# New engine orders, earlier first loads and setup work moved to ScalarE in a fused attention, scan and expert block

### What is the reference?

```python
x = x + attention(layernorm(x), ctx, seg)   # 16 heads, latent KV of 64, rotary part of 64
x = x + scan(layernorm(x))                  # conv of 4 taps, softplus dt, 8 heads, gate, RMS norm
x = x + experts(layernorm(x))               # 32 experts, top 8, silu(x w1) * (x v1), then w2

# attention: q_c = q W_dq; kv_c = kv W_kvc; q_nope = q_c W_uq; k_nope = kv_c W_uk; v = kv_c W_uv
# scores = (q_nope k_nope + rope(q_c W_qr) rope(kv_c W_kr)) * scale
# good = (k_ids <= seg) & (k_ids >= seg - 8);  out = softmax(where(good, scores, -1e30)) v W_o
# scan: z, xBC, dt = x W_in; xBC = silu(conv(xBC)); h = h exp(dt A) + dt B x; y = C h + D x
#       out = rms(y silu(z)) norm_w W_out
# experts: w = softmax top 8, renormalised; out = sum_e w_e (silu(x w1_e) * (x v1_e)) w2_e
```

### What does the change do?

The four lists of steps are new. The loads of tile 0 are issued first, and five setup loads go out from ScalarE's queue. The product of W_uq and W_uk is made in tile 0's `qc` step, in other PSUM banks; the flag is computed in tile 0's query steps and read by each engine only where its first `wide` step stands. The eight copies of the value products go from VectorE to ScalarE, and so does the scaling of W_out by norm_w (with its factor 0.5 put on norm_w beforehand).

```diff
 ORDERS = {
-    "tensor": "z:2 ga2:3 s0:1 dn0:3 ga3:3 s1:1 up2:3 dn1:3 up3:3 kv:0 ga4:3 tra:0 dn2:3 up4:3 qc:0 dec:2 kt:0 ga5:3 "
-              "up5:3 xh:2 pt00:1 gr:2 pt01:1 dn3:3 pt10:1 scan:2 pt11:1 dn4:3 pv0:1 yT:2 pv1:1 dn5:3 so:2 w_pe:1 "
-              "q0:0 ao:1 trm:2 q1:0 q2:0 lg:2 ga0:2 trb:1 q3:0 bc:1 up0:2 xp:1 ga1:2 up1:2 wr:2",
+    "tensor": "q0:1 ao:2 trm:3 q1:1 ga0:3 q2:1 trb:2 lg:3 up0:3 q3:1 ga1:3 xp:2 wr:3 bc:2 up1:3 ga2:3 dn0:3 s0:1 "
+              "z:2 up2:3 s1:1 ga3:3 up3:3 dn1:3 kv:0 ga4:3 tra:0 dn2:3 qc:0 dn3:3 up4:3 ga5:3 kt:0 dec:2 pt00:1 "
+              "up5:3 gr:2 xh:2 pt01:1 dn4:3 pt10:1 scan:2 pt11:1 pv0:1 dn5:3 yT:2 pv1:1 so:2 w_pe:1",
...
-    "vector": "w_dve:5 d_l3a:6 d_q0:4 d_l3b:6 d_x1:5 d_l2a:5 d_qa0:4 d_l2b:5 d_q1:4 d_q2:4 d_qa1:4 d_l1a:3 d_lgc:6 "
-              "d_lg0:6 d_gs0:6 d_qa2:4 d_dt0:5 d_gp0:6 d_lg1:6 d_q3:4 d_gs1:6 d_c10:5 d_qa3:4 d_l1b:3 d_c20:5 "
-              "d_c11:5 d_c30:5 d_c21:5 d_gs2:6 d_c31:5 d_mk0:4 d_c12:5 d_mx0:4 d_gp1:6 d_c13:5 d_dt1:5 d_gp2:6 "
-              "d_mk1:4 d_dt2:5 d_gs3:6 d_mx1:4 d_c22:5 d_gp3:6 d_c23:5 d_rc0:4 d_zs:5 d_c32:5 d_rot:3 d_gs4:6 "
-              "d_c14:5 d_c33:5 d_gp4:6 d_c24:5 d_c34:5 d_rc1:4 d_silu:5 d_gm:5 d_sw:5 d_gs5:6 d_gp5:6 d_y1:5 d_y2:5 "
-              "d_out:6 d_x2:5",
+    "vector": "d_gp0:6 d_gs1:6 d_q3:4 d_qa2:4 d_dt0:5 d_qa3:4 d_gp1:6 d_c10:5 d_c20:5 d_c11:5 d_c21:5 d_c12:5 "
+              "d_gs2:6 d_mk0:4 d_c30:5 d_mx0:4 d_c22:5 d_gp2:6 d_dt1:5 d_l1b:3 d_mk1:4 d_c31:5 d_gs3:6 d_gp3:6 "
+              "d_mx1:4 d_rc0:4 d_c13:5 d_c23:5 d_c32:5 d_c14:5 d_c33:5 d_c24:5 d_dt2:5 d_c34:5 d_gs4:6 d_rot:3 "
+              "d_rc1:4 d_gp4:6 d_silu:5 d_zs:5 d_gs5:6 d_gm:5 d_gp5:6 d_sw:5 d_y1:5 d_y2:5 d_x2:5 d_l3a:5 w_dve:4 "
+              "d_q0:3 d_l3b:5 d_x1:4 d_l2a:4 d_qa0:3 d_l2b:4 d_out:6 d_q1:3 d_lgc:5 d_gs0:5 d_lg0:5 d_l1a:2 d_q2:3 "
+              "d_lg1:5 d_qa1:3",
 }
...
         def _(sp):
+            sp.dma_start(x_in[:], xt[bass.ts(0, P), :]).then_inc(s_x, 16)
+            sp.dma_start(ctx_sb[:].rearrange("p b c k -> p (b c k)"), ctxT[bass.ds(0, P), :]).then_inc(s_ctx, 16)
+            sp.dma_start(c_sb[:], consts).then_inc(s_const, 16)
             for dst, src in ((wuqT_st, w_uqT), (wukT_st, w_ukT)):
                 sp.dma_start(dst, src).then_inc(s_wquery, 16)
...
-            load(0)
...
             def qc(t):
+                if t == 0:
+                    query_weights()
                 reuse(pe, masked, t * NB)
...
             def q_up(n):
                 def run(t):
+                    if t == 0 and n == 2:
+                        wide_test()
...
             def exps(b, half):
                 def run(t):
+                    if t == 0 and b == 0 and half == 0:
+                        value_copies(0)
                     act.wait_ge(max_done, t * NB + b + 1)
...
             def z(t):
+                if t == 0:
+                    act.wait_ge(s_setup_misc, 4)
+                    act.wait_ge(s_wscan, 48)
+                    for c in range(XC):
+                        fn(wout_sb[:, c, :], wout_sb[:, c, :], ACT.Copy, scale=param("norm_w")[:, c:c + 1])\
+                            .then_inc(s_wout, 1)
                 act.wait_ge(z_done, t + 1)
...
                     v.tensor_reduce(neg_max[:, b, :], probs[:, b], AX_X, ALU.max, negate=True).then_inc(max_done, 1)
-                    if t == 0:
-                        for j in range(b * VB, (b + 1) * VB):
-                            dve.wait_ge(s_value, j + 1)
-                            v.tensor_copy(wvo_sb[:, j, :], value_banks[j % VB][:, 0:D]).then_inc(s_value_ev, 1)
                 return run
```

More of the change, by code:

```diff
@@ L273, in build @@
             "x_res_loaded", "out_stored")]
+        s_table = sem("function_table_loaded")
+        s_param = sem("parameters_loaded")
+        s_wkr = sem("key_rope_weights_loaded")
+        s_setup_k = sem("key_rope_product")
+        s_setup_kev = sem("key_rope_copied")
         s_setup = sem("setup_products")
@@ L440, in _ @@
         def _(sp):
+            sp.dma_start(x_in[:], xt[bass.ts(0, P), :]).then_inc(s_x, 16)
+            sp.dma_start(ctx_sb[:].rearrange("p b c k -> p (b c k)"), ctxT[bass.ds(0, P), :]).then_inc(s_ctx, 16)
+            sp.dma_start(c_sb[:], consts).then_inc(s_const, 16)
             for dst, src in ((wuqT_st, w_uqT), (wukT_st, w_ukT)):
                 sp.dma_start(dst, src).then_inc(s_wquery, 16)
[L443 to L449, removed]
+            sp.dma_start(p_sb[:], params).then_inc(s_param, 16)
+            sp.dma_start(wq_sb[:, :, KVC:KVC + R], w_qr).then_inc(s_wquery, 16)
+            sp.dma_start(x_res[:], xt[bass.ts(0, P), :]).then_inc(s_xres, 16)
             def load(t):
@@ L489, in _, with query_weights, wide_test @@
             mm = nc.tensor.matmul
[L491 to L497, removed]
+            pe.wait_ge(s_wkr, 32)
             for c in range(DC):
                 ins = mm(ps[:, 2, c * R:(c + 1) * R], wkvcT_sb[:, c * P:(c + 1) * P], wkr_sb[:], start=True, stop=True)
[L500 to L506, removed]
+            ins.then_inc(s_setup_k, 1)
+            pe.wait_ge(s_const, 16)
+            flags = {}
+            def query_weights():
+                pe.wait_ge(s_wquery, 48)
+                for hh in range(H):
+                    bank = ps_g if hh < 8 else ps_u
+                    ins = mm(bank[0:QC, (hh % 8) * KVC:(hh % 8 + 1) * KVC], wuqT_st[:, hh, :], wukT_st[:, hh, :],
+                             start=True, stop=True)
+                    if hh % 8 == 7:
+                        ins.then_inc(s_setup, 1)
+            def wide_test():
+                pe.wait_ge(seg_step, 2)
+                mm(ps_t[0:1, 0:1], seg_out[:, 1:2], const("one"), start=True, stop=True).then_inc(flag_sum, 1)
             def wide(t):
+                if t == 0:
+                    flags["wide"] = read_flag(pe)
+                flag = flags["wide"]
                 with pe.If(flag > 0):
@@ L558, in kv @@
                 reuse(pe, masked, t * NB)
+                if t == 0:
+                    pe.wait_ge(s_wsetup, 32)
+                    pe.wait_ge(s_setup_kev, 1)
                 pe.wait_ge(s_ctx, (t + 1) * 16)
@@ L586, in run @@
                 def run(t):
+                    if t == 0 and n == 2:
+                        wide_test()
                     if n == 0:
+                        if t == 0:
+                            pe.wait_ge(s_setup_ev, 2)
                         reuse(pe, o_copied, t * NB)
@@ L603, in value_products @@
                 pe.wait_ge(s_wvalue, 32)
+                pe.wait_ge(flag_ready, 1)
                 for j in range(half * VB, (half + 1) * VB):
@@ L798, in _ @@
             fn = nc.scalar.activation
-            act.wait_ge(s_const, 48)
-            fn(a_neg[:], param("a_log"), ACT.Exp).then_inc(s_aexp, 1)
-            flag = read_flag(act)
+            act.dma_start(wkvcT_sb, w_kvcT).then_inc(s_wkr, 16)
+            act.dma_start(wkr_sb[:], w_kr).then_inc(s_wkr, 16)
+            act.dma_start(wk_sb[:, :, 0:KVC], w_kvc).then_inc(s_wsetup, 16)
+            act.dma_start(wdq_sb[:], w_dq).then_inc(s_wsetup, 16)
+            act.dma_start(seg_i[:], seg).then_inc(s_param, 16)
+            act.wait_ge(s_const, 16)
+            fn(y_ms[:], const("one"), ACT.Exp).then_inc(s_table, 1)
+            flags = {}
             def wide(t):
+                if t == 0:
+                    flags["wide"] = read_flag(act)
+                flag = flags["wide"]
                 with act.If(flag > 0):
@@ L859, in qc @@
                 fn(qcT[:], ps[0:QC, 1, 0:P], ACT.Copy).then_inc(qc_copied, 1)
+                if t == 0:
+                    act.wait_ge(s_pad, 1)
+                    act.wait_ge(s_param, 32)
+                    fn(a_neg[:], param("a_log"), ACT.Exp).then_inc(s_aexp, 1)
             def kt(t):
@@ L872, in q_up, with value_copies @@
                 return run
+            def value_copies(half):
+                for j in range(half * VB, (half + 1) * VB):
+                    act.wait_ge(s_value, j + 1)
+                    fn(wvo_sb[:, j, :], value_banks[j % VB][:, 0:D], ACT.Copy).then_inc(s_value_ev, 1)
             def exps(b, half):
                 def run(t):
+                    if t == 0 and b == 0 and half == 0:
+                        value_copies(0)
                     act.wait_ge(max_done, t * NB + b + 1)
@@ L883, in run @@
                 def run(t):
+                    if t == 0 and b == 0 and half == 0:
+                        value_copies(1)
                     act.wait_ge(pt_done, t * 4 + 2 * b + half + 1)
@@ L996, in _ @@
             gp.memset(xpad[:], 0.0).then_inc(s_pad, 1)
-            pool.wait_ge(s_const, 48)
+            pool.wait_ge(s_const, 16)
             def rsqrt(k, src, t, ready, eps_done, done):
@@ L1010, in mask_ @@
             def mask_(t):
+                if t == 0:
+                    pool.wait_ge(s_param, 32)
+                    pool.wait_ge(s_setup_misc, 1)
                 reuse(pool, masked, t * NB)
```

(52 more changed lines are left out.)

### Where does the old version spend its time?

The page is one execution under the profiler, slowest core; times in us unless marked ns, Lnnn a source line. Parts: engine busy times, 40 slices in busy tenths (PEclk is TensorE's granted clock), DMA queues, the critical chain, the costliest instruction groups (busy, mean ns, idle before and its releaser), DMA issues.

```text
span 1072.8 us, 19565 instructions
## 1 busy us (share of the span) xinstructions
PE 992.9 (93%) x7286; PEld 868.8 (81%) x7286; DVE 770.2 (72%) x1639; ACT 383.5 (36%) x1138; POOL 354.7 (33%) x373
## 2 busy tenths in 40 slices
PE   6475899999999999999999999999999999999989
PEld 5453697988889797888979788898979788897878
DVE  3548496977869596886959698695958788694732
ACT  1134234433424344343433434343334434342210
POOL 1023234151423415151342415142341515223222
PEclk9987899999999999999999999999999999999989
DMA  9430000000000000000000000000000000000000
GB/s 353 178 120 20 21 2 3 26 1 27 1 27 1 8 20 2 26 2 26 2 27 1 2 26 2 26 2 27 2 1 26 1 27 1 12 2 7 1 6 6
DMA packets 13346, 28.65 MB, mean 27 GB/s; under 512 B 3425, under 2 KB 9761, under 8 KB 12577
## 3 DMA queue, kind: packets, MB, share of 16 engines
q1 hardware_dynamic: 13216, 26.94, 7.3%
HBM read 24.84 MB, written 2.10 MB: 25 GB/s over the span
## 4 chain that ended last, share of the span: by engine, by line
PE 63%; DVE 23%; issue 5%; DMA 3%; POOL 2%; ACT 2%; SPq 1%; DVEq 0%; ACTq 0%; POOLq 0%
PE ps_y L778 11%; PE ps_g L756 9%; PE ps_u L767 9%; PE ps L620 5%; PE ps L655 5%; DVE conv L1298 5%; PE ps L637 3%; PE ps L645 3%; DMA x_in<-xt 3%; PE ps L596 3%; PE ps L730 3%; DVE conv_th L1308 3%; PE ps L679 2%; PE ps L686 2%; DVE q_rotary L1201 2%
## 5 line engine op out<-in xcount | busy, mean ns | idle before, releaser
L1062 POOL TENSOR_TENSOR hT<-gu,e_wT 128x512 f32<-128x512 f32 x96 | 132.1, 1381 | 274.6 <-DVE gu L1378 170.4
L756 PE MATMUL ps_g<-xnT,w_sb 128*128 128x128 f32 x1536 | 191.4, 278 | 0.2 <-DVE gu L1370 0.2
L756 PEld LDWEIGHTS ps_g<-xnT,w_sb 128*128 128x128 f32 x1536 | 182.1, 193 | 11.3 <-issue 10.2
L767 PE MATMUL ps_u<-xnT,v_sb 128*128 128x128 f32 x1536 | 187.7, 275 | 0.0
L767 PEld LDWEIGHTS ps_u<-xnT,v_sb 128*128 128x128 f32 x1536 | 182.2, 192 | 2.0 <-issue 0.4
L778 PE MATMUL ps_y<-w_sb,hT 128*128 128x256 f32 x768 | 183.0, 382 | 0.0
L778 PEld LDWEIGHTS ps_y<-w_sb,hT 128*128 128x128 f32 x768 | 138.5, 190 | 26.7 <-issue 11.5
L1201 DVE TENSOR_TENSOR q_rotary<-ps,c_sb 32x512 f32<-32x512 f32 (+1 forms) x192 | 133.1, 693 | 25.5 <-ACT qT L869 20.0
L878 ACT ACTIVATE probs<-probs,neg_max 128x128 f32<-128x128 f32 x256 | 99.0, 394 | 64.5 <-DVE neg_max L1230 64.5
L975 ACT ACTIVATE g_th<-ps_g 128x512 f32<-128x512 f32 x96 | 56.8, 591 | 171.4 <-PE ps_g L756 168.0
L1298 DVE SCALAR_TENSOR_TENSOR conv<-xpad,p_sb,conv 128x128 f32<-128x128 f32 x240 | 108.5, 475 | 0.7
(11 more groups left out here) (150 smaller groups left out, 1446.0 us busy)
## 6 DMA issues: line engine op xcount, KB each, us to landing
w_sb<-w SPq DMA_DIRECT2D x2, 3072.0 KB, 17.6
ctx_sb<-ctxT SPq DMA_DIRECT2D x16, 256.0 KB, 3.0
v_sb<-v SPq DMA_DIRECT2D x1, 3072.0 KB, 18.2
x_in<-xt SPq DMA_DIRECT2D x16, 128.0 KB, 3.2
x_res<-xt SPq DMA_DIRECT2D x16, 128.0 KB, 2.9
w_sb<-w_o SPq DMA_DIRECT2D x1, 2048.0 KB, 9.1
out<-x SPq DMA_DIRECT2D x16, 128.0 KB, 2.8
win_sb<-w_in SPq DMA_DIRECT2D x1, 1160.0 KB, 11.4
```

Of the source, the lines that this page charges most:

```text
L756: ins = mm(ps_g[:, j * P:(j + 1) * P], w1_sb[:, c, g * GW + j * P:g * GW + (j + 1) * P], xnT[:, 2, c, :], start=(c == 0), stop=(c == DC - 1))
L767: ins = mm(ps_u[:, j * P:(j + 1) * P], v1_sb[:, c, g * GW + j * P:g * GW + (j + 1) * P], xnT[:, 2, c, :], start=(c == 0), stop=(c == DC - 1))
L1062: gp.tensor_tensor(hT[:, g % 2, :, :], gu[:, g % 2, :].rearrange("p (c n) -> p c n", c=GC), e_wT[:, t % 2, :].unsqueeze(1).to_broadcast([P ...
```

### What were the times without the change?

| | before |
|---|---|
| median of three runs | 1074.29 us |
| the profiled execution | 1074.58 us, span 1072.8 us, granted clock 0.983 |
| PE busy | 992.9 us (93%) |
| DVE busy | 770.2 us (72%) |
| ACT busy | 383.5 us (36%) |
| POOL busy | 354.7 us (33%) |
| L1201, one query rotation product on DVE (32x512) | 693 ns |
| L778, one down matmul (128x256 out) | 382 ns |
| L1255, four output weight scalings on DVE, in the chain | 1.14 us |

### What did the forecast say?

The prediction took TensorE to bound the steady part, busy 58.22 of 60 us. From 1074.3 us it took 19.5 of steady gain and added 3.5 lost at start and end: 1058 us, between 1048 and 1069.

### Did it help?

The kernel needs nearly the same time, 0.39% less.

The changed kernel takes 1070.43 us (median of nine runs, 1065.74 to 1072.05), the kernel before 1073.5 us (nine runs): a ratio of 0.9961, interval 0.9947 to 0.9975. That is about 3 us faster, where 16 were forecast. The profiled execution after takes 1070.70 us, with a span of 1068.9 us.

A forecast was written before the change was run, and what follows sets the result against it.

The forecast's parts named there:

- The steady rounds: TensorE's wait at the head transposes goes; about 1.4 us gained a tile, 19 to 20 us over some 14 periods.
- The start and the end: 2 to 4 us lost at the start and under 1 us at the last down product; 3.5 us in the sum.
- The walk through the lists: New lists with old durations: no wait at L698, a small one at the second query product, 0.3 to 0.6 us idle per tile.
- The strongest way to the other side: In-order engines meet a new wait over 1.5 us each tile; with the slower start about 1079 us; chance of slower 0.09.
- The start: VectorE stops for early tiles' x with more query rotation behind it; first scores some 3 us later than 43.1 us.
- The setup part: Value copies and output weight scaling (1.1 us) on ScalarE return part of the start's loss; later flag test returns nothing there.

### Why the prediction had the right direction and five times the gain

The change was forecast to save 16 us (19.5 us in the steady rounds, less 3.5 at the start and the end) and saved 3, 1073.5 to 1070.43 us.

**The main cause.** The new order did make the steady rounds shorter, by 23.5 us where 19.5 were forecast, and this was taken back in two places. A late jump on TensorE (a branch over the code for segment ids beyond the first 128 keys, which does not run here) left it idle for 8.5 us in the first rounds, which the forecast had at nothing. The start and the end lost 11.1 us, where it had 3.5. So 23.5 - 8.5 - 11.1 = 3.9 us are left, by which the span is shorter. With the one down product put back that stood ahead of the jump before the change, the kernel took 1058.34 us, and with TensorE's skipped step left out 1053.69 us. With the next tile's statistics alone put back behind the query rotation on VectorE it took 1063.60 us, and with both list changes 1054.27 us.

**The steady rounds: right.** The walk through the lists said no wait ahead of the head transposes, 0.3 to 0.6 us idle per tile, about 1.4 us gained in each. Measured where nothing else disturbs, from 610 us on: 59.92 us a round (output products at 620.69, 680.61 and 740.53 us) instead of 61.5, and TensorE busy 59.60 of 60 us. Without the jump's idle, 14 rounds would have gained 23.5 us: the 15.0 measured and 8.5 of idle. The excess over the forecast is in part luck: 1.7 us of it is a single product, the second tile's attention output, which took 5.31 us at a granted clock of 0.68 before the change and 3.62 at 1.00 after.

**The jump: the step that failed.** The prediction walked through matmuls and semaphores, and did not count the branch over this code as a piece of work. Before the change the last down product (1.73 us) stood between the last value product and the scan's output product. The output product's inputs were then ready early, and from the third tile's round on the branch on TensorE's sequencer began 3.7 us before the output product ended, while the engine was still at the down product (at 241.6 us, with the end at 245.29), and a packet of the instruction queue started 2.1 to 2.7 us before that end. The new list moves the down product ahead; the output product follows the value product at once, the branch begins only 2.1 to 2.2 us before its end and the packet 1.05 to 1.26 us, and the first work behind the jump waits 1.3 to 1.7 us in five rounds, 1.3, 0.7 and 0.4 in the next three, and not at all later. In those five rounds the branch lasted 3.28 to 3.80 us and TensorE went on 0.2 us after its end, so a start 3.7 us ahead hides nearly all of it. Putting the down product back moved the branch to 3.7 us ahead and the packet to 2.1 to 2.7 us, and took this idle from 8.5 to 0.7 us. Leaving the step out on TensorE took it to nothing, the packets from 80 to 59, and the 14 rounds from 845.6 to 835.6 us. A rival, an engine that is late from the start and catches up by 610 us, is ruled out: the run with the statistics put back was 6 to 7 us earlier in these rounds and had the idle in the same rounds behind the same number of matmuls.

The forecast should have asked at each jump how long before the end of the queued work the sequencer gets there: the trace of the kernel before has the branch with 3.3 to 3.7 us in four of these rounds, from 180 to 369 us, and 3.7 us of work queued behind its start, of which the new list leaves 2.2. Why the later rounds lose less, and the last ones nothing, is not shown. Their branch lasts 0.32 to 0.42 us from 434 us on, though a packet starts at the same place. In the three rounds with 1.32, 0.70 and 0.43 us the idle stands behind some of the work that follows the jump, three or four matmuls later each round; TensorE goes on there 3.5 to 3.8 us after the branch begins, as it does after 3.5 to 4.0 us in the five rounds before.

**The strongest way to the other side: half right.** It named a new wait each tile of over 1.5 us, for instance VectorE held at the gate product. TensorE's up product waits up to 0.3 us a round for VectorE's product of gate and up; the wait of up to 1.7 us came behind the jump instead, where no semaphore shows it.

**The start: right in kind, mis-sized by 7.6 us.** The loss at the start and the end was put at 3.5 us. It was 10.13 us up to the second tile's output product, and 0.94 at the end. The first scores were forecast 3 us later, and began 2.5 later (45.64 after 43.12 us). The step that failed was to count this stop once. VectorE stops in front of every early tile's x, and the third tile's x is fetched only behind the first tile's output, so a delay before the first stop moves the second one and is added to there: the third tile's statistics began 6.8 us later (89.11 after 82.30), the second scores 8.8 us later (97.49 after 88.66). Between the first scores and that fetch the forecast also lacked 1.2 us more idle at the first jump (2.65 after 1.47 us) and 2.4 us for the first tile's output product, which ran at a lower granted clock (5.99 us at 0.60 after, 3.62 us at 1.00 before). Putting the statistics back behind the rotation took 6.8 us off the whole.

**The setup part: wrong.** It was said to give a part of the loss back. With the lists of before kept and only loads, setup copies and flag test changed, the kernel took 1079.25 us against 1074.20, some 5 us slower. In that run TensorE waits 2.37 us ahead of the query product behind the first jump instead of 1.47, and the first tile's attention output product takes 4.73 us at a granted clock of 0.76 instead of 3.62 at 1.00; the second tile's x was there at 41.2 us instead of 38.8, though in seven executions with these loads that came anywhere from 38.3 to 42.7. Reading the flag on TensorE earlier gave 1066.91 us, 3.5 less than the changed kernel but not clear of noise, and 2.42 us of idle there, so the read is not shown to be the cost. How the 5 us divide between the landing, the jump and the clock is not settled.

### What carries over to other kernels?

A branch over code that never runs has a place in the order like any other step: put work whose inputs are ready early just ahead of it, so that the sequencer reaches it while the engine still has enough queued (here a branch of 3.3 to 3.9 us was hidden but for 0.4 us at most with 3.7 us queued, and left 1.3 to 1.7 us of idle with 2.1 to 2.2), and look for idle time that ends on no engine right behind it. Where an engine works strictly in order, put the step that waits for a load behind everything that the current tile still needs, and count a stop again for each tile whose load hangs on the one before. When lists are searched with durations from a trace, check whether the start and the branches are in the model: here a walk through one steady round had neither.

### What was not expected of the hardware?

The idle behind a jump depended on where in the code it stood: in the changed kernel, with the branch 2.2 us and the packet 1.05 to 1.26 us ahead in every round from the third tile's on, there were 1.74 us of idle in the round at 315 us, with a branch of 3.80 us, and none from 620 us on, with branches of 0.32 to 0.42 us. The landing of the second tile's x varied by 4.5 us between executions with the same loads ahead of it: its statistics began at 38.28 us in the changed kernel and at 42.74 in the run with both list changes. The first tile's attention output product took 3.62 us behind 0.70, 1.47 and 2.42 us of idle, but 4.73 behind 2.37, 5.30 behind 3.16, 5.31 behind 3.48, 5.94 behind 2.78 and 5.99 behind 2.65; before the change the second tile's took 5.31 behind 1.83. So the idle just ahead does not alone decide whether the granted clock falls. Where it did (a mean of 0.60 to 0.76 over these products, 1.00 over those of 3.62 us), the fall cost 1.1 to 2.4 us, up to nearly as much as the idle itself.
